# One decoder kernel on eight cores: exponentials reordered, the residual summed on TensorE in two layouts, the query split shared, statistics moved

## The chip, the cores and the metric

The kernel runs on all 8 cores of one Trainium2 chip; a batch element goes to two cores, and no core talks to another. The metric is the device time of the slowest core in microseconds (us). Engines are named as in the profile: PE is TensorE (PEld its weight loads), DVE is VectorE, ACT is ScalarE, POOL is GpSimd, SP is the engine that issues most DMAs.

## The reference

x is (4, 256, 128), the context (4, 1601, 128), with 16 heads of 8. Three residual steps follow each other:

```
x = x + self_attention(layernorm(x))      # causal; head 0 decides by a cumulated sum which keys every head drops
x = x + cross_attention(layernorm(x), ctx, ctx)   # 16 heads, 1601 keys, softmax, projection Wo
x = x + moe(layernorm(x))                 # 2 shared and 8 routed gated experts, the best two by router
layernorm(x) = (x - mean) / sqrt(var + 1e-5)
```

Each core owns 128 query rows.

## The kernel before

One function `build` writes the program of each engine in an order by hand; the engines meet at semaphores only (`wait_ge`, `then_inc`), and each engine runs its own list strictly in order. There is no planner. The work falls into a front (layer norms, self attention, projection, queries of the cross attention), a loop over eight pairs of heads, and a tail (last sums, output projection, experts).

**Minima and exponentials of the self attention.** The scores are kept negated in banks of PSUM: for the first key tile in two banks per half of the heads (`neg_bank[half]`), for the last keys in `late_bank` (both halves). DVE finds each row's minimum over the keys (`smin`, L1257), PE turns the minima (`turn_minima`, L696), a copy puts them into `sminT` (ACT for the first half, DVE at L1266 for the second), and PE subtracts them from the banks with selection matmuls of 16 rows (`less_minima`, L708). Decay terms (`less_decay`, L627) and dropped keys (`add_drop`, L634) are accumulated into the same banks by matmuls with identities. ACT then takes the exponentials (`self_exps`, L1071), three per half, in the order early bank 0, late bank, early bank 1. PE multiplies with the values (`self_sums`, L725), DVE copies the sums (L1251), PE turns them (L736).

**Projection and second layer norm.** DVE norms the sums (L1270, L1272), PE turns the rows (L779), ACT keeps them as `ycT` (L1082). PE multiplies with the projection whose columns are centred (`wp_c`, L787); DVE adds the centred input (L1310, `x1[:, 1]`), PE transposes (L790), ACT copies to `x1cT` (L1085), and PE multiplies with the query weights (L793). Beside it DVE squares and sums (L1313, `var2`), POOL raises to the power -1/2 (L503, `rstd2`). A second projection with the plain weights gives the uncentred residual `x1[:, 0]` (L791, L1316). Between these PE computes values of the cross attention (`cross_values`, L617), which ACT keeps (`keep_values`, L1038).

**Queries.** DVE scales and adds the bias (`q2`, L1321) and splits the result into three bf16 terms (L1324 to L1333); ACT spreads the terms into the slots of `q2_terms` (L1092), first 16 columns (the first pair, `PAIR`) and then the other 112; PE stacks them with identity matmuls (`stack_queries`, L806), DVE or ACT keep them as `Qx`.

**The loop.** The 1601 keys of each pair are covered by four sets. PE makes the scores of a set (`max_set`, L822), DVE reduces it to its maximum (L1341, 32 sets in all), joins four sets (L1347), POOL splits the joined maximum into two terms (L513, L515), PE stacks queries with maxima (`max_rows`, L832) and ACT keeps them (`Qm`, L1118). Then PE computes scores (L842), ACT the exponentials (L1134, L1137), PE the sums with the values (L894). PE's list runs in steps n, four to a pair: in step n it issues scores of step n, the set n + 7, the second head's scores where a step has them apart, and sums of earlier steps. Set n + 7 waits until DVE has taken the set n + 5. `keep_warm` are matmuls without use. Behind set `CENTRE_AFTER` (the ninth, index 8) DVE runs three instructions that centre the residual with its output bias (`x1b`, L1362 to L1366), whose result is read at L1373 in the tail. DVE's list goes on with the copy `yT` (L1352).

## Time and profile before

| what | us |
|---|---|
| median of 3 runs | 95.84 |
| lowest and highest run | 93.9, 95.98 |
| the profiled execution itself | 93.57 |
| its span on the slowest core (core 3; all cores 91.4 to 91.8, granted clock 1.00 on each) | 91.8 |
| busy in it: PE, DVE, ACT, POOL | 82.4, 67.7, 51.9, 21.4 |

The profile is one execution. Times in its rows are microseconds from the start of the span, durations likewise unless marked ns. The difference between the execution's own time and its span lies before the first and behind the last instruction. "Idle before" in square brackets is how long the engine stood still ahead of a row, and the arrow names what ended it.

### The profile page before, as it was taken

To read this page: it belongs to the slowest core of one execution; us is meant where nothing else is said; L and a number is where in the kernel's file an instruction comes from. 1 tells how busy PE (TensorE), PEld (TensorE's weight loads), DVE (VectorE), ACT (ScalarE), POOL (GpSimd) and SP (SyncE) were. 2 spreads that over 40 slices of the span, in tenths; PEclk is the share of its full clock that TensorE was granted. 3 is DMA by queue.
4 is the path that set the end of the run, shared out by engine and by line. 5 is a ranking of instruction groups with operands and counts; after the bars stand their busy time and mean duration, and the time that the engine had idled before them with its cause. 6 is when DMAs were issued, how large, how long until landed. Compare 5 with 4: busy or idle time off the path is not lost.

```text
span 91.8 us, 2669 instructions; the slowest of 8 cores (91.4 to 91.8 us)
## 1 busy us (share of the span) xinstructions
PE 82.4 (90%) x1070; PEld 49.6 (54%) x1070; DVE 67.7 (74%) x187; ACT 51.9 (57%) x115; POOL 21.4 (23%) x58
## 2 busy tenths in 40 slices
PE   5979899999999999689898999998999899979790
PEld 1314553556536878133356676665667686736270
DVE  5547899999949646699999999999999002285840
ACT  4025159800256135841797999999799958212850
POOL 6248799920000002004070610101010100012000
DMA  1989912659999980000000000000000000000000
GB/s 32 138 198 259 353 33 85 272 75 342 244 254 263 192 320 7 0 0 0 4 7 0 4 7 0 7 0 0 7 0 7 0 0 0 7 0 4 0 0 29
DMA packets 3308, 7.22 MB, mean 79 GB/s; under 512 B 480, under 2 KB 1504, under 8 KB 3296
## 3 DMA queue, kind: packets, MB, share of 16 engines
q1 hardware_dynamic: 2720, 5.82, 23.0%
q10 hardware_dynamic: 576, 1.24, 5.8%
q8 instruction: 8, 0.13, 0.6%
q14 instruction: 4, 0.03, 0.1%
HBM read 5.76 MB, written 1.30 MB: 77 GB/s over the span
## 4 chain that ended last, share of the span: by engine, by line
PE 48%; DVE 37%; issue 5%; DMA 3%; ACT 2%; POOL 2%; DVEq 0%; POOLq 0%
PE p_y L894 12%; DVE set_max L1341 12%; PE p_sc L842 9%; PE p_mx L822 4%; DVE top L1232 4%; DVE top L1230 3%; DMA xin<-in_x 3%; PE p_mx L596 2%; PE p_mx L905 2%; PE p_mx L617 2%; DVE raw L1257 2%; POOL rstd L458 1%; ACT probs L1134 1%; PE p_sc L993 1%; PE p_mx L894 1%
## 5 line engine op out<-in xcount | busy, mean ns | idle before, releaser
L1341 DVE TENSOR_REDUCE set_max<-p_mx 128x2 f32<-128x802 f32 x32 | 30.2, 986 | 1.0 <-PE p_mx L822 0.5
L1134 ACT ACTIVATE probs<-p_sc 128x512 f32<-128x512 f32 x48 | 27.0, 595 | 3.9 <-PE p_sc L842 3.1
L842 PE MATMUL p_sc<-Qm,Kx 64*128 64x128 bf16 (+1 forms) x208 | 14.4, 219 | 0.5 <-ACT probs L1134 0.4
L894 PE MATMUL p_y<-probs,Vx 128*32 128x128 f32 (+1 forms) x392 | 14.3, 270 | 0.0
L822 PE MATMUL p_mx<-Kx,Qx 64*128 64x401 bf16 x64 | 11.7, 334 | 1.7 <-DVE set_max L1341 1.0
L842 PEld LDWEIGHTS p_sc<-Qm,Kx 64*128 64x128 bf16 (+1 forms) x208 | 8.8, 95 | 6.7 <-ACT probs L1134 2.7
L894 PEld LDWEIGHTS p_y<-probs,Vx 128*32 128x32 f32 (+1 forms) x392 | 9.4, 109 | 2.5 <-ACT probs L1134 0.9
L513 POOL CAST q_terms<-xmax 128x2 bf16<-128x2 f32 x8 | 1.5, 192 | 29.7 <-DVE xmax L1347 29.7
L1031 ACT ACTIVATE k_part<-p_mx,col 128x1024 bf16<-128x1024 f32 (+1 forms) x6 | 5.2, 928 | 2.7 <-PE p_mx L559 2.5
L539 PE MATMUL p_mx<-warm 128*128 128x512 bf16 x14 | 5.8, 559 | 1.0 <-DVE warm L1198 1.0
L1257 DVE CUSTOM_DVE_ANT_0 raw<-p_mx,penalty 128x256 f32<-128x256 f32 x16 | 5.7, 419 | 0.0
L822 PEld LDWEIGHTS p_mx<-Kx,Qx 64*128 64x128 bf16 x64 | 3.6, 96 | 3.9 <-DVE set_max L1341 2.7
L1352 DVE COPY yT<-p_y 128x512 f32<-128x512 f32 (+1 forms) x2 | 1.2, 620 | 5.0 <-PE p_y L894 5.0
L539 PE MATMUL p_sc<-warm 128*128 128x512 bf16 x16 | 4.6, 382 | 0.0
L596 PE MATMUL p_mx<-k_sb,q_head 32*128 32x256 f32 x32 | 3.9, 398 | 0.4 <-DVE smin L1257 0.2
L503 POOL TENSOR_TENSOR rstd<-var,minus_half 128x1 f32<-128x1 f32 x1 | 0.6, 560 | 15.4 <-DVE var L1313 15.4
L596 PEld LDWEIGHTS p_mx<-k_sb,q_head 32*128 32x128 f32 x32 | 2.7, 184 | 1.8 <-issue 1.7
L539 PEld LDWEIGHTS p_mx<-warm 128*128 128x128 bf16 x14 | 1.8, 135 | 3.4 <-issue 2.2
L1059 ACT ACTIVATE sminT<-p_mx 16x128 bf16<-16x128 f32 x1 | 0.3, 266 | 5.8 <-PE p_mx L696 5.8
L1118 ACT ACTIVATE Qm<-p_sc 128x128 bf16<-128x128 f32 x8 | 2.2, 273 | 2.1 <-PE p_sc L832 2.1
L1137 ACT ACTIVATE probs<-p_sc 65x256 f32<-65x256 f32 x7 | 2.7, 379 | 0.9 <-PE p_sc L842 0.5
L559 PE MATMUL p_mx<-ctx_sb,w 128*128 128x512 f32 (+1 forms) x8 | 3.1, 516 | 0.0
(259 smaller groups left out, 153.1 us busy)
## 6 DMA issues: line engine op xcount, KB each, us to landing
scr_k<-k_part SPq DMA_DIRECT2D x3, 400.2 KB, 3.0
Kx<-scr_k ACTq DMA_DIRECT2D x3, 400.2 KB, 8.0
Kx<-scr_k SPq DMA_DIRECT2D x3, 400.2 KB, 9.3
w<-in_w_all SPq DMA_DIRECT2D x1, 960.0 KB, 9.1
ctx_sb<-in_ctxT SPq DMA_DIRECT2D x1, 512.0 KB, 7.3
mask<-in_masks SPq DMA_DIRECT2D x1, 358.0 KB, 5.6
rowb<-in_row_bias SPq DMA_DIRECT2D x1, 324.0 KB, 7.9
ctx_sb<-in_ctxT SPq DMA_DIRECT2D x1, 288.5 KB, 7.6
```

The lines of the kernel that those rows point to most:

```text
L539: pe.matmul(bank, warm[:], warm[:].unsqueeze(1).to_broadcast([P, QUAD, P]), start=True, stop=True)
L559: pe.matmul(p_mx[:, i, 0:n], w[:, W_XK:W_XK + C], ctx_sb[:, k0:k0 + n], start=True, stop=True).then_inc(kx_made, 1)
L596: mm = pe.matmul(raw_bank[g][:, s * T:(s + 1) * T], q_head[rows, 2 * half + s, :], k_sb[rows, :], start=True, stop=True)
L822: mm = pe.matmul(p_mx[:, 2 - 2 * (idx % 2) + s, 0:PIECE], Qx[rows, p, :], Kx[rows, p, PIECE_AT[u]:PIECE_AT[u] + PIECE], start=True, stop=True)
L842: return pe.matmul(sc_bank(unit(n, s))[0:keys, c0:c0 + OWN], Kx[rows, p, c * P:c * P + keys], Qm[rows, p, :], start=True, stop=True)
L894: mm = pe.matmul(y_bank[part][tile0:tile0 + VCOLS, y0 + q0:y0 + q0 + width], Vx[0:rows, v0:v0 + VCOLS], probs[0:rows, (2 * n + s) % PROBS, ...
L1031: nc.scalar.activation(k_part[:, part, k0:k1], p_mx[:].rearrange("p b n -> p (b n)")[:, k0:k1], ACT.Identity, bias=col[:, B_XK:B_XK + 1]). ...
L1134: nc.scalar.activation(probs[0:rows, e + s, 0:width], sc_bank(unit(n, s))[0:rows, 0:width], ACT.Exp).then_inc(bank_done, 1)
L1230: nc.vector.max(top8[:], src).then_inc(top_step, 1)
L1232: nc.vector.match_replace(top[:, r % 2, :], top8[:], src, TAKEN).then_inc(top_step, 1)
L1257: nc.vector.tensor_tensor_reduce(raw[:, h, :], raw_bank[pair % QUAD][:, s * T:(s + 1) * T], penalty[:], 1.0, HUGE, ALU.add, ALU.min, smin[ ...
L1341: nc.vector.tensor_reduce(set_max[:, p % 2, :, u:u + 1], p_mx[:, 2 - 2 * (idx % 2):4 - 2 * (idx % 2), 0:PIECE], AX.X, ALU.max).then_inc(se ...
```

## The change

Five edits, all of order and of the engine that does a thing; results are the same but for rounding.

1. For the second half of the heads, the minima are taken off the late bank first, and its exponential comes first; the decay and drop matmuls of the second early bank move from ahead of the minima to between them.
2. The centred residual is summed by PE: identity matmuls bring the centred input into PSUM in both layouts and the projection accumulates on it, rows in `p_s0` and transposed in `p_s1`. DVE copies the transposed one to `x1cT`. ACT squares the rows with a column more (it brings in the epsilon) and sums them to `var2`. The uncentred projection goes to `p_w`. Value products on PE are laid out anew around it.
3. DVE splits 16 columns of the queries only; POOL splits the other 112 in four instructions, and ACT spreads those behind its last value copy.
4. `x1b` is centred behind the last set instead of the ninth.
5. In the first steps of pairs 0 and 1 both heads' scores stand ahead of the set, and the two `keep_warm` matmuls of step 1 go.

```diff
@@ -116,7 +116,8 @@
 
 
 SETS_AHEAD = SETS + 3
-CENTRE_AFTER = 2 * SETS
+CENTRE_AFTER = NP * SETS - 1
+EVEN_PAIRS = 2
 KEEP_AFTER = SETS_AHEAD + STEPS * Y_PARTS[1][0] + 1
 
...
@@ -232,7 +233,7 @@
         yrow = {k: sb(k + "yrow", [P, C]) for k in "sx"}
         ycT = {k: sb(k + "ycT", [P, OWN]) for k in "sx"}
 
-        xb, x1 = sb("xb", [P, 2, C]), sb("x1", [P, 2, C])
+        xb, x1 = sb("xb", [P, 2, C + 1]), sb("x1", [P, C])
         wp_c = sb("wp_c", [P, C])
...
-        square = sb("square", [P, C])
+        square = sb("square", [P, C + 1])
...
+            nc.gpsimd.memset(xb[:, 1, C:], (C * EPS) ** 0.5).then_inc(pads_ready, 1)
             pool.wait_ge(var2_ready, 1)
             nc.gpsimd.tensor_tensor(rstd2[:], var2[:], minus_half[:, 0], ALU.pow).then_inc(rstd2_ready, 1)
+
+            pool.wait_ge(q2_kept, 1)
+            nc.gpsimd.tensor_copy(q2_part[:, 0, PAIR:], q2[:, PAIR:]).then_inc(q2_rest, 1)
+            pool.wait_ge(q2_rest, 1)
+            nc.gpsimd.tensor_tensor(q2[:, PAIR:], q2[:, PAIR:], q2_part[:, 0, PAIR:], ALU.subtract).then_inc(q2_rest, 1)
+            pool.wait_ge(q2_rest, 2)
+            nc.gpsimd.tensor_copy(q2_part[:, 1, PAIR:], q2[:, PAIR:]).then_inc(q2_rest, 1)
+            pool.wait_ge(q2_rest, 3)
+            nc.gpsimd.tensor_tensor(q2_part[:, 2, PAIR:], q2[:, PAIR:], q2_part[:, 1, PAIR:],
+                                    ALU.subtract).then_inc(q2_rest, 1)
...
                     pool.wait_ge(x1_ready, 1)
                     pool.wait_ge(bias_ready, 1)
-                    nc.gpsimd.tensor_tensor(x1b[:, 0], x1[:, 0], out_bias[:], ALU.add).then_inc(x1b_ready, 1)
+                    nc.gpsimd.tensor_tensor(x1b[:, 0], x1[:], out_bias[:], ALU.add).then_inc(x1b_ready, 1)
...
-            def ready_scores(half):
-                pe.wait_ge(sel_ready, 1)
-                pe.wait_ge(smin_kept, half + 1)
-                less_minima(half, range(0, 4), 0)
-                less_minima(half, range(0, 8), 1)
-                less_minima(half, range(4, 8), 0)
-
...
             turn_minima(0)
             add_drop(late_bank[:, 1], 1)
             pe.wait_ge(tiles_made, 3)
-            ready_scores(0)
+            pe.wait_ge(sel_ready, 1)
+            pe.wait_ge(smin_kept, 1)
+            less_minima(0, range(0, 4), 0)
+            less_minima(0, range(0, 8), 1)
+            less_minima(0, range(4, 8), 0)
 
             pe.wait_ge(smin_ready, 12)
             early_scores(1, (0, 2), True).then_inc(tiles_made, 1)
-            for bank in neg_bank[1]:
-                less_decay(bank, 0, False)
+            less_decay(neg_bank[1][0], 0, False)
             turn_minima(1)
             pe.wait_ge(tiles_made, 4)
             early_scores(1, (1, 3), False).then_inc(tiles_made, 1)
-            for bank in neg_bank[1]:
-                add_drop(bank, 0)
+            add_drop(neg_bank[1][0], 0)
             pe.wait_ge(tiles_made, 5)
             pe.wait_ge(sexp_ready, 3)
-            ready_scores(1)
+            pe.wait_ge(smin_kept, 2)
+            less_minima(1, range(0, 8), 1)
+            less_minima(1, range(0, 4), 0)
+            less_decay(neg_bank[1][1], 0, False)
+            add_drop(neg_bank[1][1], 0)
+            less_minima(1, range(4, 8), 0)
             pe.wait_ge(vs_ready, 1)
             self_sums(0)
...
             turn_rows("s", C)
             cross_values(0, slice(3, 4))
-            cross_values(1, slice(0, 1))
+            pe.wait_ge(xb_step, 3)
+            pe.wait_ge(pads_ready, 3)
+            pe.matmul(p_s0[:, 0:C + 1], ident[:], xb[:, 1], start=True, stop=False, skip_group_check=True)
+            pe.matmul(p_s1[:, C:C + OWN], xb[:, 1, 0:C], ident[:], start=True, stop=False, skip_group_check=True)
             pe.wait_ge(ycT_kept["s"], 1)
 
             pe.wait_ge(wp_ready, 1)
-            pe.matmul(p_s0[:, 0:C], ycT["s"][:], wp_c[:], start=True, stop=True).then_inc(proj_made["s"], 1)
-            cross_values(1, slice(1, 3))
-            pe.wait_ge(x1c_ready, 1)
-            pe.transpose(p_w[:, 0:OWN], x1[:, 1, :], ident[:]).then_inc(x1cT_made, 1)
-            pe.matmul(p_s0[:, C:2 * C], ycT["s"][:], w[:, W_PROJ:W_PROJ + C], start=True, stop=True).then_inc(proj_made["s"], 1)
+            pe.matmul(p_s0[:, 0:C], ycT["s"][:], wp_c[:], start=False, stop=True,
+                      skip_group_check=True).then_inc(proj_made["s"], 1)
+            pe.matmul(p_s1[:, C:C + OWN], wp_c[:], ycT["s"][:], start=False, stop=True,
+                      skip_group_check=True).then_inc(x1cT_made, 1)
+            pe.wait_ge(bias_ready, 1)
+            pe.matmul(p_w[:, 0:C], ycT["s"][:], w[:, W_PROJ:W_PROJ + C], start=True, stop=True).then_inc(proj_made["s"], 1)
+            cross_values(1, slice(0, 3))
             pe.wait_ge(x1cT_kept, 1)
             pe.matmul(p_s1[:, 0:C], x1cT[:], w[:, W_XQ:W_XQ + C], start=True, stop=True).then_inc(q2_made, 1)
             cross_values(1, slice(3, 4))
             pe.wait_ge(vx_kept, 1)
             cross_values(2)
-            pe.wait_ge(x1_ready, 1)
+            pe.wait_ge(var2_ready, 1)
             cross_values(3)
             keep_warm(p_mx[:, 2])
...
             max_set(2)
             pe.wait_ge(q2_spread, 5)
+            pe.wait_ge(x1_ready, 1)
             stack_queries(1)
             stack_queries(2)
             max_set(3)
...
                     apart(n, 0)
                 else:
                     scores(n)
+                even = apart and p < EVEN_PAIRS and i == 0
+                if even:
+                    apart(n, 1)
                 if n + SETS_AHEAD < NP * SETS:
                     max_set(n + SETS_AHEAD)
-                if apart:
+                if apart and not even:
                     apart(n, 1)
                 if i == STEPS - 2 and p < LAST:
...
-                if n < 2:
+                if n == 0:
                     keep_warm(p_y[:, :], 2)
...
-            def self_exps(half, n):
-
-                act.wait_ge(st_made, 3 * half + n + 1)
+            def self_exps(half, n, made):
+
+                act.wait_ge(st_made, made)
...
-            for half in range(2):
-                for n in range(3):
-                    self_exps(half, n)
+            for i, (half, n) in enumerate(((0, 0), (0, 1), (0, 2), (1, 1), (1, 0), (1, 2))):
+                self_exps(half, n, i + 1)
 
             act.wait_ge(bv_turned, 1)
             nc.scalar.activation(bv_wide[:], p_w[:, 0:P], ACT.Copy).then_inc(bv_ready, 1)
             act.wait_ge(const_step, 5)
             act.wait_ge(ycT_made["s"], 1)
             nc.scalar.activation(ycT["s"][:], p_y[:, 0:OWN], ACT.Copy).then_inc(ycT_kept["s"], 1)
+            act.wait_ge(proj_made["s"], 1)
+            nc.scalar.activation(square[:], p_s0[:, 0:C + 1], ACT.Square, scale=(D / C) ** 0.5,
+                                 accum_out=var2[:]).then_inc(var2_ready, 1)
             keep_values(0)
-            act.wait_ge(x1cT_made, 1)
-            nc.scalar.activation(x1cT[:], p_w[:, 0:OWN], ACT.Copy).then_inc(x1cT_kept, 1)
             keep_values(1)
             keep_values(2)
...
             spread(0, 0, PAIR)
             act.wait_ge(q2_split, 2)
             spread(1, 0, PAIR)
-            spread(0, PAIR, C)
-            spread(1, PAIR, C)
-            act.wait_ge(q2_split, 4)
-            spread(2, PAIR, C)
             keep_values(3)
+            for part in range(3):
+                act.wait_ge(q2_rest, (1, 3, 4)[part])
+                spread(part, PAIR, C)
...
             dve.wait_ge(xb_step, 3)
             dve.wait_ge(proj_made["s"], 1)
-            nc.vector.tensor_tensor(x1[:, 1], p_s0[:, 0:C], xb[:, 1], ALU.add).then_inc(x1c_ready, 1)
-
-            dve.wait_ge(x1c_ready, 1)
-            nc.vector.tensor_tensor_reduce(square[:], x1[:, 1], x1[:, 1], D / C, D * EPS, ALU.mult, ALU.add,
-                                           var2[:]).then_inc(var2_ready, 1)
+            dve.wait_ge(x1cT_made, 1)
+            nc.vector.tensor_copy(x1cT[:], p_s1[:, C:C + OWN]).then_inc(x1cT_kept, 1)
             dve.wait_ge(proj_made["s"], 2)
-            nc.vector.tensor_tensor(x1[:, 0], p_s0[:, C:2 * C], xb[:, 0], ALU.add).then_inc(x1_ready, 1)
+            nc.vector.tensor_tensor(x1[:], p_w[:, 0:C], xb[:, 0, 0:C], ALU.add).then_inc(x1_ready, 1)
 
             dve.wait_ge(bq_ready, 1)
             dve.wait_ge(q2_made, 1)
@@ -1321,16 +1338,15 @@
             nc.vector.scalar_tensor_tensor(out=q2[:], in0=p_s1[:, 0:C], scalar=rstd2[:], in1=bq_row[:], op0=ALU.mult,
                                            op1=ALU.add).then_inc(q2_kept, 1)
             dve.wait_ge(q2_kept, 1)
-            nc.vector.tensor_copy(q2_part[:, 0], q2[:]).then_inc(q2_split, 1)
+            nc.vector.tensor_copy(q2_part[:, 0, 0:PAIR], q2[:, 0:PAIR]).then_inc(q2_split, 1)
             dve.wait_ge(q2_split, 1)
-            nc.vector.tensor_tensor(q2[:], q2[:], q2_part[:, 0], ALU.subtract).then_inc(q2_step, 1)
+            nc.vector.tensor_tensor(q2[:, 0:PAIR], q2[:, 0:PAIR], q2_part[:, 0, 0:PAIR], ALU.subtract).then_inc(q2_step, 1)
             dve.wait_ge(q2_step, 1)
-            nc.vector.tensor_copy(q2_part[:, 1], q2[:]).then_inc(q2_split, 1)
+            nc.vector.tensor_copy(q2_part[:, 1, 0:PAIR], q2[:, 0:PAIR]).then_inc(q2_split, 1)
             dve.wait_ge(q2_split, 2)
             dve.wait_ge(terms_cleared, 1)
             nc.vector.tensor_tensor(q2_terms[:, 0:PAIR, Q_SLOTS[2][0]], q2[:, 0:PAIR], q2_part[:, 1, 0:PAIR],
                                     ALU.subtract).then_inc(q2_split, 1)
-            nc.vector.tensor_tensor(q2_part[:, 2, PAIR:], q2[:, PAIR:], q2_part[:, 1, PAIR:], ALU.subtract).then_inc(q2_split, 1)
 
             dve.wait_ge(qx_made, 1)
             nc.vector.tensor_copy(Qx[:, 0], stack_bank[0][:, 0:OWN]).then_inc(qx_dve, 1)
```

Left out are declarations, semaphore names and slices that only follow from the wider `xb` and `square`.

## Rows read from the trace of the kernel before

**Rows 1.** The page's chain that ended last, share of the span by engine

```profile
PE 48%; DVE 37%; issue 5%; DMA 3%; ACT 2%; POOL 2%; DVEq 0%; POOLq 0%
```

**Rows 2.** Timeline, minima: start, duration, engine, line, operation, out<-in, count [idle before]

```profile
25.67 1.04 PE L627 MATMUL p_mx<-neg_ident_bf,decay 128*128 128x512 bf16 x4
26.89 0.28 DVE L1266 CAST sminT<-p_mx 16x128 bf16<-16x128 f32 x1 [1.13 <-PE p_mx L696]
...
28.42 0.38 PE L708 MATMUL p_mx<-sminT,sel 16*128 16x128 bf16 x4
28.73 0.54 PE L725 MATMUL p_sc<-sprobsT,Vs 128*32 128x128 f32 x16
```

**Rows 3.** Timeline, projection and second layer norm

```profile
32.73 0.61 PE L617 MATMUL p_mx<-w,ctx_sb 128*128 128x128 f32 x4
...
33.31 0.49 PE L787 MATMUL p_sc<-wp_c,sycT 128*128 128x128 f32 x2
...
33.91 0.29 DVE L1310 TENSOR_TENSOR x<-p_sc,xb 128x128 f32<-128x128 f32 x1 [1.21 <-PE p_sc L787]
...
34.62 0.28 ACT L1085 ACTIVATE x1cT<-p_sc 128x128 f32<-128x128 f32 x1 [0.87 <-PE p_sc L790]
34.62 0.56 POOL L503 TENSOR_TENSOR rstd<-var,minus_half 128x1 f32<-128x1 f32 x1 [15.39 <-DVE var L1313]
...
34.95 0.49 PE L793 MATMUL p_sc<-w,x1cT 128*128 128x128 f32 x2
```

**Rows 4.** Timeline, query split on DVE, with an 8-column cast of earlier

```profile
25.39 0.17 DVE L1244 CAST smin_terms<-smin 128x8 bf16<-128x8 f32 x1
...
35.55 0.35 DVE L1321 SCALAR_TENSOR_TENSOR q<-p_sc,rstd,bq_row 128x128 f32<-128x128 f32 x1 [0.41 <-PE p_sc L793]
...
35.93 0.23 DVE L1324 CAST q_part<-q 128x128 bf16<-128x128 f32 x1
...
36.78 0.23 DVE L1331 TENSOR_TENSOR q_terms<-q,q_part 128x16 bf16<-128x16 f32 x1
...
37.17 0.22 PE L806 MATMUL p_y<-ident_bf,q_terms 128*128 128x128 bf16 x1 [0.18 <-DVE q_part L1333]
```

**Rows 5.** Timeline, POOL's additions of 128 columns, ACT's spreads, PE's later stacks

```profile
16.84 0.46 POOL L491 TENSOR_TENSOR xb<-xin,rowb 128x128 f32<-128x128 f32 x1
...
36.78 1.60 ACT L1092 ACTIVATE q_terms<-q_part 128x32 bf16<-128x32 bf16 x4 [0.16 <-DVE q_part L1328]
...
39.57 0.56 PE L806 MATMUL p_sc<-ident_bf,q_terms 128*128 128x128 bf16 x7
...
42.62 0.45 POOL L519 TENSOR_TENSOR x1b<-x,out_bias 128x128 f32<-128x128 f32 x1
```

**Rows 6.** Timeline of DVE in the loop

```profile
38.24 3.69 DVE L1341 TENSOR_REDUCE set_max<-p_mx 128x2 f32<-128x802 f32 x4 [0.53 <-PE p_mx L822]
...
42.05 3.68 DVE L1341 TENSOR_REDUCE set_max<-p_mx 128x2 f32<-128x802 f32 x4
...
46.75 0.28 DVE L1362 BATCH_NORM_STATS2 x1b_stats<-x1b 128x6 f32<-128x128 f32 x1
...
47.48 2.79 DVE L1341 TENSOR_REDUCE set_max<-p_mx 128x2 f32<-128x802 f32 x3
...
76.00 0.56 DVE L1352 COPY yT<-p_y 128x384 f32<-128x384 f32 x1 [4.96 <-PE p_y L894]
```

**Rows 7.** Timeline of ACT: the copies that begin a pair of heads (pairs 0, 1, 2, 4)

```profile
43.00 0.28 ACT L1118 ACTIVATE Qm<-p_sc 128x128 bf16<-128x128 f32 x1 [2.07 <-PE p_sc L832]
...
47.05 0.27 ACT L1118 ACTIVATE Qm<-p_sc 128x128 bf16<-128x128 f32 x1
...
51.72 0.27 ACT L1118 ACTIVATE Qm<-p_sc 128x128 bf16<-128x128 f32 x1
...
59.69 0.27 ACT L1118 ACTIVATE Qm<-p_sc 128x128 bf16<-128x128 f32 x1
```

**Rows 8.** Timeline of ACT: its only table load

```profile
1.19 1.28 ACT L1010 ACT_TABLE_LOAD   x1 [1.19 <-PEq L1521]
```

More of the change, by code:

```diff
@@ L338, in build @@
             {k: sem(n + k) for k in "sx"} for n in ("rden_ready_", "yrow_ready_", "ycT_made_", "ycT_kept_", "proj_made_"))
-        xb_step, wp_ready, x1c_ready, x1_ready = (sem(n) for n in ("xb_step", "wp_ready", "x1c_ready", "x1_ready"))
+        xb_step, wp_ready, x1_ready = (sem(n) for n in ("xb_step", "wp_ready", "x1_ready"))
         x1cT_made, x1cT_kept, var2_ready, rstd2_ready = (
             sem(n) for n in ("x1cT_made", "x1cT_kept", "var2_ready", "rstd2_ready"))
-        bq_ready, q2_made, q2_kept, q2_step, q2_split, q2_spread = (
-            sem(n) for n in ("bq_ready", "q2_made", "q2_kept", "q2_step", "q2_split", "q2_spread"))
+        bq_ready, q2_made, q2_kept, q2_step, q2_split, q2_rest, q2_spread = (
+            sem(n) for n in ("bq_ready", "q2_made", "q2_kept", "q2_step", "q2_split", "q2_rest", "q2_spread"))
         qx_made, qx_dve, qx_act = sem("qx_made"), sem("qx_dve"), sem("qx_act")
@@ L1287, in _ @@
             dve.wait_ge(xb_ready, 1)
-            nc.vector.bn_stats(xb_stats[:], xb[:, 0]).then_inc(xb_step, 1)
+            nc.vector.bn_stats(xb_stats[:], xb[:, 0, 0:C]).then_inc(xb_step, 1)
             dve.wait_ge(xb_step, 1)
@@ L1390, in _ @@
             dve.wait_ge(x2c_ready, 1)
-            nc.vector.tensor_tensor_reduce(square[:], x2[:, 1], x2[:, 1], 1.0 / C, EPS, ALU.mult, ALU.add,
+            nc.vector.tensor_tensor_reduce(square[:, 0:C], x2[:, 1], x2[:, 1], 1.0 / C, EPS, ALU.mult, ALU.add,
                                            var3[:]).then_inc(var3_ready, 1)
```

4 lines of the change are left out of this document (2 added, 2 removed).

## The prediction, made before the result was known

> **What bounds the kernel now.** I read the page's summary first [rows 1]: of the 91.8 us span TensorE (PE) holds 48% of the chain that ended last and VectorE (DVE) 37%, so each stage has to be read by itself. The program is a front (to about 38.2 us), a loop over eight head pairs (to about 78 us) and a tail. The change touches the end of the front and the start of the loop.
>
> In the timeline of the minima stage [rows 2] PE streams almost without a break from 25.67 to the first self sums at 28.73, while DVE's copy of `sminT` (26.89) waits 1.13 us for PE. In the projection and query stage [rows 3, 4] the chain is a relay, one instruction at a time: PE projection 33.31, DVE residual 33.91, a PE transpose, ACT copy 34.62, PE query product 34.95, DVE `q2` 35.55, split steps on DVE to 36.78, PE stacking 37.17, first key-set maximum 38.24. In the loop DVE's timeline [rows 6] shows sets at 0.90 us each (four in 3.69, three in 2.79) and 3.81 us a pair (38.24 to 42.05), with one hole: at 46.75, where the tenth set was due, the three centring instructions of `x1b` begin, and the set starts at 47.48. ACT's copies `Qm` mark the pairs [rows 7]: 43.00, 47.05, 51.72, so pairs of 4.05 and 4.67 us; the two behind (to 59.69) take 7.97, or 3.98 each, the even pace at which ACT and PE hand banks to each other.
>
> **The change, part by part.** The sum is made against the profiled execution, 93.57 us (span 91.8 and 1.8 around it). That execution lies 2.3 under the median of the three runs shown, 95.84, and near the lowest, 93.9.
>
> *Exponentials and minima.* Two `less_decay` matmuls and one `add_drop` of the second bank move behind the minima. The four decays of 25.67 stream at 0.22 each [rows 2], so the turn of the minima and with it `sminT` (26.89) come 0.44 earlier. That is worth something only if DVE's queue is what holds the self sums back, and PE has just as many matmuls to stream ahead of `self_sums(0)`. It also gets two more changes between 16-row selections and full-height weights; such a change costs about 0.09 in the rows (four L708 of 0.055 from 28.42 would end the stream at 28.64, and the sums issue at 28.73). No exponential is awaited: `self_sums(0)` needs those of the first half, and by the waits the later ones were done first. Ends: a gain of 0.44 (all of `sminT`'s lead), a loss of 0.36 (each change double the row's). I take a loss of 0.15, nearest to the PE rows, since PE is the stream that has no hole.
>
> *Residual in both layouts.* Removed: the DVE addition (33.91), the transpose, ACT's copy (34.62). Added: two identity matmuls, a second projection, a DVE copy. One fp32 product streams for 0.22 (two L617 products from 32.73, four records at 0.11). Ahead of the projection PE now has one value product and two residual ones: 32.73 + 3 x 0.22 = 33.39 against 33.31 before. The transposed projection issues at 33.61 and is done at 33.61 + 0.49 = 34.10 (the duration of L787); DVE copies from 34.21 to 34.50. But in order behind it on PE stand the third projection (33.83) and three value products instead of the former two, until 34.05 + 0.66 = 34.71. So the query product starts at about 34.74 instead of 34.95 and the gain is 0.21; without the fillers it would be 34.56, a gain of 0.39 (upper end), and nothing is the lower end. The squares move to ACT, which the trace doesn't show: between 0.28 (ACT's copy of that size) and 0.56 (twice that, if reading out the sum costs as much again); I take 0.3, its shape being the copy's. Then `var2` is there at 34.3 and POOL's power (0.56, as now) at 34.95, while `q2` waits for PE until 35.34; up to 0.4 more is hidden there. Behind the square on ACT wait the value copies and the first query spread.
>
> *Queries' split.* DVE now takes 16 columns. From `q2` to the third split step is 1.23 us (35.55 to 36.78); its first step of 0.38 stays, three follow at 0.20 (a 16-column operation is nearest to the 8-column cast of 0.17 [rows 4], and 0.03 lie between `q2`'s end and its successor in the first step): 0.98, a gain of 0.25. Together 0.46 at DVE. What is late next is ACT, which has to finish three value copies and two spreads (about 36.7); PE then stacks at 36.84 instead of 37.17. I take 0.33 for both parts together. POOL's four steps on 112 columns cost at most the 0.46 of its additions of 128 columns [rows 5], so under 2.0 with their waits: from 35.7 to 37.7 at the latest. ACT's three long spreads (with the short one 1.60 now, from 36.78 [rows 5]) follow the last value copy and end at about 38.8. Queued behind that wait on PE are the other stacks and set 3; before, PE came there at 39.57 [rows 5], because it first waits for the first set to be taken. So about 0.4 of cover, and 0.4 more until DVE starves. Cost nothing; with the cover gone, microsecond for microsecond.
>
> What the Trainium skill says on *GPSIMD Engine Reference*, Key points, speaks against this: POOL shares its SBUF interfaces with DVE and contends with DVE instructions that have two SBUF inputs or use both ports. The trace has one pair to weigh it by: an addition of 128x128 took 0.46 beside DVE's `top` operations, which read SBUF, and 0.45 beside the PSUM-reading sets [rows 5]; this shows nothing lost on POOL's side.
>
> *Statistics behind the last set.* The hole from 46.75 to 47.48 is 0.73 of DVE. Moved behind the last set its three instructions stand ahead of a copy at 76.00, before which DVE now sits idle for 4.96 us [rows 6]; that hides them, and the centred rows are read later still. Were the idle time gone, they would cost their 0.73 there.
>
> *Both heads ahead of the set, one warm pair fewer.* In pair 0 the second head's scores no longer stand behind a set that waits for DVE. Removed are two warm matmuls. Both feed the same pace, so I take the loop's start as one sum. `Qm` went from 43.00 to 51.72, 8.72 us in two pairs; without the hole two pairs go at ACT's and PE's pace: 7.97, a gain of 0.75. Upper end: DVE's pace, 2 x 3.81 = 7.62, a gain of 1.10. Lower end 0.3, if PE (which from pair 1 on has the sums) or ACT takes up most of the hole. From pair 2 on the work is the same, only earlier; the last `Qm` and the tail are shifted as a block.
>
> Sum: -0.15 + 0.33 + 0.75 = 0.93 us, so 93.57 - 0.93 = 92.6.
>
> **The rivals.**
> - *Everything adds up.* The minima's lead counts (0.44), the residual gives 0.39 and the split 0.25 in full, the loop starts at DVE's pace (1.10): 2.18 at most, typically 1.9, so 91.7. For it: DVE leads until the hole. Against: ACT's queue stands behind every query step.
> - *The hole was covered.* Taking the centring away only uncovers PE and ACT in pair 1, and the loop's start gives 0.3: 93.57 - 0.3 = 93.3. For it: pair 0 has no hole and still takes 4.05. Against: the pair with the hole, 4.67, is longer than each of the others by about what the hole lasts [rows 7].
> - *POOL slows DVE's split.* If the three short DVE steps doubled (0.17 to 0.34) and POOL's four ran with them, 0.5 would go: 93.1. By the rule cited above this is the outcome; the rows of POOL don't bear it out.
> - *Slower: a table.* ACT's only table load costs 1.28 us [rows 8] and serves copy, exponential and tanh. If `Square` were in none of these, a load ahead of it takes the power from 34.95 to 36.2 and `q2` from 35.34 to 36.3 (+0.95), and a second ahead of the loop's exponentials costs 1.28: 92.6 + 2.2 = 94.8. It decides as soon as the first load exists. The Trainium skill, *ScalarE: Activation LUTs*, Table sets: the hidden batching unit, says that cheap functions such as copy are in every set, which the single load here agrees with for the copy.
>
> **How the numbers follow.** Forecast 0.55; everything adds up 0.15; hole covered 0.17; POOL slows DVE 0.06; table 0.07. Under 2% (1.9 us) this kernel's change can't be told from none. Faster than that: the first rival, 0.15. Slower than that: most of the table's case with its own uncertainty on top, 0.05. Within: 0.80. The range: lowest 91.6 (0.9 from the front, 1.1 from the loop), while the bounds at the other side (front -0.2, loop 0.3) end at 93.5 on the footing of the profiled execution; a median like the one shown lies 2.3 higher, 95.84 - 0.93 = 94.9, and the range reaches there: 91.6 to 94.9.
>
> **What would show it.** `Qm` of pair 0 near 42.8, of pair 1 near 46.7, of pair 2 near 50.7, then pairs of 3.98 as before. No three centring rows between sets 8 and 9. The query product on PE right behind value products (fillers) and not behind its copy. The turn of the minima 0.44 earlier, but `self_sums(0)` no earlier. One table load. Wrong would be: a `self_sums(0)` clearly ahead of 28.7, a PE stack ahead of set 3 that waits for ACT's spreads, or a pair 1 still over 4.2 us.

## The result and the profile after

The changed kernel took 94.0 us in the median of 4 executions (93.08, 92.94, 94.88, 94.82), the kernel before 94.9 (95.98, 93.9, 95.84, 93.8). The ratio is 0.991, with an interval of 0.988 to 0.994: a small gain, inside 2%. The profiled execution of the changed kernel is the one of 93.08 us. Ratios here and below compare executions near each kernel's fastest (within 1.5%), so of the kernels that often lose a core's clock they hold mostly the executions that didn't; the medians hold all, and one execution in which a whole die ran slower is left out of my counts.

The page and the list of cores of the changed kernel, first its summary, the chain's shares and two cores:

```profile
span 91.3 us, 2679 instructions; the slowest of 8 cores (90.1 to 91.3 us)
...
PE 61%; DVE 21%; ACT 5%; issue 5%; DMA 3%; POOL 2%; DVEq 0%; POOLq 0%
...
core 3: 90.3 us, clock 1.000
...
core 7: 91.3 us, clock 1.000
```

Before, the cores stood at 91.4 to 91.8. Core by core, seven of the eight are 0.6 to 1.5 us shorter and core 7 only 0.2; the slowest of each execution differ by 0.5. Core 7 starts late, upstream of every edit. The timeline of PE on core 7 of the changed kernel (start, duration, instruction, count, [idle before]):

```profile
11.44 1.96 PE L571 MATMUL p_mx<-ctx_sb,w 128*128 128x512 f32 x4 [0.90 <-issue]
```

On core 3 the same product starts at 10.59 without that hole. Core 7's first raw minimum starts at 19.90, 1.34 behind the start of its `penalty` (18.56); the smallest such distance is 0.45. Such lateness was in most kernels, of either order (up to 1.09 in E1 and E6, 2.91 on one core of E4, 3.80 on one core of E9). So I read every stage as a distance from the first raw minimum (`raw`), and compare core with core. Undisturbed cores agree to 0.02 us:

| kernel | raw to first `ysT` copy | to `q2` | to first set | to `Qm` 0 | `Qm` 0 to 1 | `Qm` 0 to 2 | `Qm` 2 to 7 | `Qm` 7 to `logits` | `Qm` 7 to end |
|---|---|---|---|---|---|---|---|---|---|
| before | 10.20 | 6.21 | 2.69 | 4.76 | 4.05 | 8.72 | 20.32 | 11.93 | 17.33 |
| after | 10.41 | 5.92 | 2.70 | 4.75 | 3.83 | 7.97 or 8.11 | 20.27 | 11.57 | 16.97 |

(Each column runs from the start of one row to the start of the next named; "end" is the start of the final addition. Of the two values for `Qm` 0 to 2, four cores show each.) The change is therefore worth -0.21 at the minima, +0.29 to `q2`, 0.00 in the split, +0.75 (or +0.61) in the loop's start, +0.05 in the rest of the loop and +0.36 in the tail: 1.2 us (1.1 with the +0.61). Yet two of the four executions took 94.8 and 94.9. In these, single cores had a mean granted clock of 0.963 or 0.981 and spans of 91.8 to 93.1, the others 1.00 and at most 91.0. The experiments had to say whether that belongs to the change.

The loop in the changed kernel, ACT's and DVE's timelines on core 7, to be laid beside [rows 6, 7]:

```profile
43.67 0.28 ACT L1138 ACTIVATE Qm<-p_sc 128x128 bf16<-128x128 f32 x1 [2.07 <-PE p_sc L849]
...
47.50 0.27 ACT L1138 ACTIVATE Qm<-p_sc 128x128 bf16<-128x128 f32 x1
...
51.77 0.27 ACT L1138 ACTIVATE Qm<-p_sc 128x128 bf16<-128x128 f32 x1
...
70.95 0.28 DVE L1378 BATCH_NORM_STATS2 x1b_stats<-x1b 128x6 f32<-128x128 f32 x1
...
76.00 0.56 DVE L1368 COPY yT<-p_y 128x384 f32<-128x384 f32 x1 [4.23 <-PE p_y L911]
```

The statistics sit behind the last set, and DVE still idles 4.23 us before `yT` [rows 6: 4.96]; the 0.73 between is exactly their cost, hidden. Pair 0 lasts 3.83 instead of 4.05; pair 1 lasts 4.27 here and 4.14 on the cores with 7.97, instead of 4.67.

The relay into the queries on core 7, PE, ACT, DVE and POOL together, to be laid beside [rows 3, 4]:

```profile
34.36 0.41 PE L802 MATMUL p_sc<-wp_c,sycT 128*128 128x128 f32 x2
34.61 0.39 PE L804 MATMUL p_sc<-sycT,wp_c 128*128 128x128 f32 x2
34.81 0.28 ACT L1104 ACTIVATE square<-p_sc 128x129 f32<-128x129 f32 x1 [0.58 <-PE p_sc L802]
...
35.05 0.83 PE L629 MATMUL p_mx<-w,ctx_sb 128*128 128x128 f32 x6
35.13 0.29 DVE L1331 COPY x1cT<-p_sc 128x128 f32<-128x128 f32 x1 [1.46 <-PE p_sc L804]
...
35.73 0.39 PE L810 MATMUL p_sc<-w,x1cT 128*128 128x128 f32 x2
...
36.22 0.35 DVE L1338 SCALAR_TENSOR_TENSOR q<-p_sc,rstd,bq_row 128x128 f32<-128x128 f32 x1 [0.60 <-PE p_sc L810]
36.60 0.18 DVE L1341 CAST q_part<-q 128x16 bf16<-128x16 f32 x1
36.81 0.18 DVE L1343 TENSOR_TENSOR q<-q,q_part 128x16 f32<-128x16 f32 x1
36.99 0.40 POOL L510 TENSOR_TENSOR q<-q,q_part 128x112 f32<-128x112 f32 x1
37.02 0.40 DVE L1345 CAST q_part<-q 128x16 bf16<-128x16 f32 x1
```

The copy `x1cT` is there at 35.42, and the query product starts at 35.73: PE streams its value products (L629) until then. And in the last two lines DVE's second cast of 16 columns takes 0.40, the first took 0.18: it ends with POOL's subtraction.

### The profile page after: what moved, and what is told of

The parts are those of the page before. It is cut to its first block, busy times and chain, and to the rows that moved or that the text cites. A ratio compares the mean times of both kernels' runs of the same rounds, so it can differ in the third digit from the quotient of the medians.

```text
span 91.3 us, 2679 instructions; the slowest of 8 cores (90.1 to 91.3 us)
## 1 busy us (share of the span) xinstructions
PE 81.6 (89%) x1073; PEld 49.6 (54%) x1073; DVE 67.3 (74%) x184; ACT 51.9 (57%) x116; POOL 22.7 (25%) x63
## 4 chain that ended last, share of the span: by engine, by line
PE 61%; DVE 21%; ACT 5%; issue 5%; DMA 3%; POOL 2%; DVEq 0%; POOLq 0%
PE p_y L911 13%; DVE set_max L1357 10%; PE p_sc L859 10%; PE p_mx L839 4%; PE p_mx L608 4%; PE p_mx L571 3%; ACT k_part L1052 3%; DMA xin<-in_x 3%; PE p_mx L922 2%; PE p_mx L629 2%; POOL rstd L459 1%; ACT probs L1154 1%; PE p_mx L652 1%; PE p_sc L1014 1%; PE p_sc L849 1%
## 5 line engine op out<-in xcount | busy, mean ns | idle before, releaser
L859 PE MATMUL p_sc<-Qm,Kx 64*128 64x128 bf16 (+1 forms) x208 | 13.9, 219 | 1.1 <-ACT probs L1154 0.9
L505 POOL TENSOR_TENSOR rstd<-var,minus_half 128x1 f32<-128x1 f32 x1 | 0.6, 560 | 16.1 <-ACT square L1104 16.1
L542 POOL TENSOR_TENSOR rstd<-var,minus_half 128x1 f32<-128x1 f32 x1 | 0.6, 573 | 10.7 <-DVE var L1407 10.7
```

The lines of the kernel that those rows point to most:

```text
L859: return pe.matmul(sc_bank(unit(n, s))[0:keys, c0:c0 + OWN], Kx[rows, p, c * P:c * P + keys], Qm[rows, p, :], start=True, stop=True)
```

## Experiments

**Theory after the comparison**: the loop's start gains through centring and the two heads as forecast; POOL holds DVE in the split; the minima edit costs time; the tail's 0.36 has a cause that no edit names. **Rivals**: the gain in the loop is a shift of the same wait to another pair; the split has no gain because ACT's spreads are late; the slow executions are no work of the change; the tail gains through something in the diff.

**E1: on the kernel before, only the statistics moved.**

```diff
-CENTRE_AFTER = 2 * SETS
+CENTRE_AFTER = NP * SETS - 1
```

> The kernel before, with the centring of x1b behind the last set and nothing else of the change. Lengths are read between the same instructions on every core. Theory 'the hole was bare': the two pairs from the first Qm to the third fall from 8.72 us to about 8.0 to 8.1, nearly all of the gain of the whole change there (7.97 to 8.10). Rival 'the hole was covered, the loop start pays': they stay over 8.5. On the tail (last Qm to the final addition, 17.33 before, 16.97 after): if the centring's place is what shortened it, it is 16.97 here too; if it depends on how many instructions DVE has behind it, 17.33, since this kernel has as many as before.

Measured: `Qm` 0 to 2 fell from 8.72 to 8.07; the tail stayed at 17.33. So the hole was worth 0.65 by itself, and the tail's gain is not due to the statistics' place.

**E2: on the kernel before, only the loop's start** (both heads ahead of the set in pairs 0 and 1, one warm pair fewer).

```diff
+EVEN_PAIRS = 2
...
+                even = apart and p < EVEN_PAIRS and i == 0
+                if even:
+                    apart(n, 1)
...
-                if apart:
+                if apart and not even:
...
-                if n < 2:
+                if n == 0:
```

> The kernel before, with both heads' scores ahead of the set in pairs 0 and 1 and without the two warm matmuls of step 1; the centring stays behind the ninth set. Theory 'the hole was bare': the two pairs stay at 8.6 to 8.72, as DVE's hole still sets them; pair 0 falls from 4.05 to about 3.85 and pair 1 grows by as much. Rival: over half of the 0.75 is here, 8.3 or less.

Measured: pair 0 took 3.83, and `Qm` 0 to 2 took 8.50, 0.22 less and a little more than I expected. Alone the two parts give 0.65 and 0.22, together 0.75: at 7.97 the pairs have the pace of those behind them, and the last 0.12 is swallowed. On the cores that show 8.11, the two edits together give no more than E1 alone (8.07).

**E3: the changed kernel, POOL's first subtraction held back** until DVE's second cast is done.

```diff
+            pool.wait_ge(q2_split, 2)
             nc.gpsimd.tensor_tensor(q2[:, PAIR:], q2[:, PAIR:], q2_part[:, 0, PAIR:], ALU.subtract).then_inc(q2_rest, 1)
```

> The changed kernel, with one wait more: POOL's first subtraction of the query split waits until DVE has done its second cast. Theory 'POOL holds DVE's cast': that cast took 0.40 us while a POOL subtraction ran and ended with it, where the first took 0.18; now it takes 0.18, and from q2 to the first set it is about 2.5 instead of 2.70. Rival 'the cast is slow by itself' (an in-place operand or its successor's wait): 0.40 and 2.70 again. Should ACT be the one that PE waits for, the cast is short and the length stays at 2.6 to 2.7.

Measured: `q2` to the first set took 2.47 instead of 2.70. The timeline of core 3, DVE, POOL and PE:

```profile
36.02 0.17 DVE L1346 CAST q_part<-q 128x16 bf16<-128x16 f32 x1
...
36.34 0.40 POOL L511 TENSOR_TENSOR q<-q,q_part 128x112 f32<-128x112 f32 x1 [0.43 <-DVE q_part L1346]
...
36.62 0.22 PE L824 MATMUL p_y<-ident_bf,q_terms 128*128 128x128 bf16 x1
```

The cast is back at 0.17, so the 0.23 was POOL's. ACT's spreads, the rival, were not what held the set.

**E6: the changed kernel, the whole split on DVE.** POOL's four instructions are out, and DVE's go over 128 columns:

```diff
-            nc.gpsimd.tensor_copy(q2_part[:, 0, PAIR:], q2[:, PAIR:]).then_inc(q2_rest, 1)
...
-                                    ALU.subtract).then_inc(q2_rest, 1)
```

> The changed kernel with the whole query split on DVE and ACT's spreads in the order of before. Theory 'the share on POOL shortened DVE's steps and lost it again to the held cast': from q2 to the first set about 2.70, as with the split (2.70) and as before (2.69), while the variant in which POOL waits has 2.47. Rival 'ACT, not DVE, sets this stretch': about 2.5 here too. From the first set to the first Qm 4.76 in either case, as ACT's later spreads have slack.

Measured: 2.69, the same as the split on two engines. What POOL takes off DVE it gives back by holding it.

**E7: the changed kernel, the last value products behind the query product.**

```diff
-            cross_values(1, slice(0, 3))
+            cross_values(1, slice(0, 2))
...
-            cross_values(1, slice(3, 4))
+            cross_values(1, slice(2, 4))
```

> The changed kernel with one of the three value products that stand ahead of the query product moved behind it. Theory of the forecast, 'the fillers set the query product': in the changed kernel its copy of x1cT is done about 0.25 before PE takes the product up; one product less is 0.22 less, so from the first copy of self sums to q2 5.70 to 5.75 instead of 5.92, if the square and the power are in time (they ended 0.4 before q2). Rival: 5.92, because q2 then waits for rstd2 or PE for the copy.

Measured: `ysT` to `q2` took 5.77 instead of 5.92. On core 3 the query product now starts at 34.58, right behind DVE's copy of `x1cT` (34.20 to 34.49), so no more is to be had here. The forecast had named the fillers as the query product's releaser, and they were.

**E5: the changed kernel with the minima and exponentials as before.** The rest of the change stays.

```diff
-            less_decay(neg_bank[1][0], 0, False)
+            for bank in neg_bank[1]:
+                less_decay(bank, 0, False)
...
-            less_minima(1, range(0, 8), 1)
             less_minima(1, range(0, 4), 0)
-            less_decay(neg_bank[1][1], 0, False)
-            add_drop(neg_bank[1][1], 0)
+            less_minima(1, range(0, 8), 1)
             less_minima(1, range(4, 8), 0)
```

(`add_drop` and the order of the exponentials go back likewise.)

> The changed kernel with the order of the second half's minima and exponentials as before (decays and drops of both banks ahead of the minima, first early bank first). Theory 'two more changes between selections and full-height weights cost PE 0.10 each': from the first raw minimum to the first copy of self sums 10.20 again instead of 10.41. Rival 'the earlier sminT pays somewhere behind': that length shrinks but the next one, to q2 (5.92 now), grows by as much, so that the sum of 16.32 stays.

Measured: `raw` to `ysT` 10.20, all else as in the changed kernel; 92.4 us in its one execution.

**E4 and E8: the tail.** Three short writes of one column into a buffer that nothing reads, on DVE, behind the last set and so ahead of the tail, once in the changed kernel (E4) and once in the kernel before (E8):

```diff
+            for i in range(3):
+                nc.vector.memset(spare[:, i:i + 1], 0.0)
             keep_sums(1)
```

> The changed kernel, with three one-column memsets on DVE in its idle stretch behind the last set (4 us long), so that DVE has as many instructions in front of the tail as before the change. Theory 'the stall of 0.35 us ahead of the logits hangs on the place of an instruction in DVE's list': the tail from the last Qm to the final addition goes from 16.97 back to about 17.3, with all of it right ahead of the logits. Rival 'it hangs on something else of the change' (the wider tiles, the banks, the centring's place): it stays at 16.97.

> The kernel before, with the same three one-column memsets on DVE behind the last set. If the stall ahead of the logits sits at one fixed place of DVE's instruction list, three more instructions shift that place to another instruction: the tail goes from 17.33 to about 16.97, or the stall shows elsewhere. If instead any list at least as long as that of before has it, the tail stays at 17.33. Everything ahead of the tail as before (10.20, 6.21, 2.69, 8.72).

Measured: E4 lost the tail's gain (`Qm` 7 to the end 17.33), and E8, the kernel before with three *more* instructions, got it (16.96). The timeline on core 3, before first, then the changed kernel (both with the PE product that `logits` reads), then E4, then E8:

```profile
82.70 0.71 PE L975 MATMUL p_mx<-w,x2cT 128*128 128x264 f32 x2 [0.37 <-ACT x2cT L1149]
...
83.98 0.23 DVE L1407 SCALAR_TENSOR_TENSOR logits<-p_mx,rstd,rowb 128x8 f32<-128x8 f32 x1 [0.85 <-PE p_mx L975]
```

```profile
81.73 0.71 PE L996 MATMUL p_mx<-w,x2cT 128*128 128x264 f32 x2 [0.37 <-ACT x2cT L1169]
...
82.65 0.23 DVE L1423 SCALAR_TENSOR_TENSOR logits<-p_mx,rstd,rowb 128x8 f32<-128x8 f32 x1 [0.49 <-PE p_mx L996]
```

```profile
83.08 0.23 DVE L1426 SCALAR_TENSOR_TENSOR logits<-p_mx,rstd,rowb 128x8 f32<-128x8 f32 x1 [0.85 <-PE p_mx L997]
```

```profile
83.35 0.23 DVE L1410 SCALAR_TENSOR_TENSOR logits<-p_mx,rstd,rowb 128x8 f32<-128x8 f32 x1 [0.49 <-PE p_mx L976]
```

The idle time in the brackets ends with PE in all four, yet is 0.85 or 0.49. PE's product starts 1.28 ahead of `logits` before (82.70) and 0.92 ahead of it in the changed kernel (81.73), with the same 0.71 of duration. So the 0.36 are DVE's own, ahead of one instruction, and go with how many instructions stand ahead of it on DVE: the page of the profile counts 187 in all before and 184 in the changed kernel; E4 has 187, E8 190.

**E11 and E12: the same with two and with five writes**, in the changed kernel (`range(2)`, `range(5)`).

> The changed kernel with two instead of three memsets on DVE behind the last set. Nought, and three more than before's list, had a tail of 16.97, three had 17.33. If the stall needs a certain instruction (the one ahead of which the list is cut) to be the one that waits for PE, two give 16.97 or a part of the stall; if a range of lengths has it, 17.33.

> The same with five memsets, between three (17.33) and six (which the kernel before with three more corresponds to, 16.97). One certain place: 16.97. A range that three and five share: 17.33.

Measured: E12 (189) has a tail of 16.97, E11 (186) 17.06. DVE's timeline on core 3 in E11:

```profile
82.76 0.23 DVE L1426 SCALAR_TENSOR_TENSOR logits<-p_mx,rstd,rowb 128x8 f32<-128x8 f32 x1 [0.49 <-PE p_mx L997]
83.17 0.18 DVE L1429 MAX8 best<-logits 128x8 f32<-128x14 f32 x1 [0.18 <-DVE logits L1426]
```

With one instruction fewer than in E4 the pause sits one instruction later, behind `logits`, and only 0.18 of it shows. So it belongs to a place in DVE's list, not to an operation. With the counts on either side (184, 185 in E6, 189, 190) the tail shows none of it; it may then be hidden in another wait. What the chip does at that place no run shows.

**E10: the changed kernel again, and E9: three things mended**, that is E5's order, E3's wait and E7's product order in one kernel, side by side.

> The changed kernel itself, to read it against the kernel before and the mended one on one chip. The stage lengths give 1.1 to 1.25 us a core; if the slowest core has its context no later than before's, 0.987 of before; if the lateness of the first raw minimum (0.46 us behind the penalty at best, up to 2.9 seen) falls on some core each time, in both kernels alike, 0.987 too, and only a kernel-dependent lateness gives 0.99 or more.

> The changed kernel with three edits at once: minima and exponentials in the order of before, POOL's first subtraction waiting for DVE's second cast, one value product behind the query product. If the stages add, from raw minimum to self sums 10.20, to q2 5.77, to the first set 2.47, and the rest as in the changed kernel (7.97 or 8.11, 20.27, 16.97): 0.58 less than the changed kernel on every core, so about 92.4 in runs and 0.980 to 0.984 of before. Rival 'a gain ahead of q2 is eaten by ACT's value copies': q2 to the first set 2.6 or more, and 0.4 in all.

Measured: the changed kernel 94.75 in the median of 12 executions, with a ratio of 0.993 (0.989 to 0.998) among those near its fastest, where I had expected 0.987; E9 91.86 in the median of 7, ratio 0.980 (0.977 to 0.983), the fastest kernel of the study. The kernel before, 16 executions beside them, had a median of 93.7. E9's split took 2.60, not 2.47: on its core 3 DVE's cast is at 0.17 (35.69), but PE comes to the first stack only at 36.42, behind its value products and a warm matmul of 36.18. By the stages the two kernels differ by 0.21 + 0.15 + 0.10 = 0.46, yet their medians by 2.9. The list of cores shows where the rest is: in 8 of 11 of E10's executions single cores had a granted clock of 0.963 to 0.982 and spans of 91.7 to 93.3, while the others had 1.00 and mostly 90.1 to 90.7. The three without took 92.53, 92.58 and 92.66, which is 1.1 under 93.7, the median of the 24 executions of the kernel before in which no core lost clock; the stages gave 1.2. The eight with it took 93.5 to 95.05. Over all 15 executions of the changed kernel the median is 94.7, against 93.75 over 29 of the kernel before: **the change gains 1.1 us where the clock holds, and in 10 of these 15 executions it does not hold**.

**E13: the kernel before with the minima edit alone; E14: E5 again, timed.** If the edit costs the clock, it must do so without the rest of the change, and the rest without it must not.

```diff
-            ready_scores(1)
+            pe.wait_ge(smin_kept, 2)
+            less_minima(1, range(0, 8), 1)
+            less_minima(1, range(0, 4), 0)
+            less_decay(neg_bank[1][1], 0, False)
+            add_drop(neg_bank[1][1], 0)
+            less_minima(1, range(4, 8), 0)
```

(With the loops over `neg_bank[1]` ahead of it cut to the first bank, and the exponentials in the changed order.)

> The kernel before with the minima edit alone. Theory 'this edit invites the clock drop': first raw minimum to self sums 10.41 on undisturbed cores, everything else as before, so 0.2 us slower there (1.002 of before), and a core with a mean granted clock under 0.99 in about half of the executions or more. Rival 'chance, or another part of the change': 2 of 16 executions as in the kernel before.

> The changed kernel without the minima edit (as e5), timed. The stages give 1.46 us a core against before: 0.984 to 0.986. Theory: a core under 0.99 in at most a fifth of the executions (before had 2 of 16, the mended kernel 2 of 7). Rival 'another part of the change brings the drops': as often as in the changed kernel (9 of 12).

Measured: E13 96.2, ratio **1.022** (1.016 to 1.028), with the stage at 10.41; a core lost clock in 6 of 6 executions. E14 92.3, ratio **0.983** (0.980 to 0.986), in 0 of 6. The list of cores of E13:

```profile
core 1: 91.6 us, clock 1.000
core 2: 94.4 us, clock 0.964
```

and the stretches of its core 2 (length, busy time of PE, PEld, DVE, ACT, POOL with counts, granted clock, DMA share, GB/s):

```profile
26.00:27.00 1.00, 1.00 (x7) 0.48 (x6) 0.62 (x3) 0.28 (x1) 0.00 (x0) 1.00 0.84 253
27.00:28.00 1.00, 1.00 (x14) 0.62 (x13) 0.89 (x5) 0.33 (x1) 0.00 (x0) 0.71 1.07 339
28.00:29.00 1.00, 1.00 (x4) 0.27 (x3) 0.78 (x4) 0.76 (x2) 0.00 (x0) 0.50 0.87 167
...
33.00:34.00 1.00, 1.00 (x24) 0.80 (x15) 0.47 (x2) 0.00 (x0) 0.00 (x0) 0.50 0.95 329
34.00:36.00 2.00, 1.99 (x16) 1.77 (x14) 0.86 (x4) 0.47 (x3) 0.00 (x0) 0.94 0.50 196
```

PE is busy in every one of these, and the clock still goes from 1.00 to 0.50 (the 1.2 GHz level) between 27 and 28 us and stays there to about 34. On core 3 of the kernel before, PE is as busy between 26 and 29 us, and the clock stays at 1.00. PE's timeline on core 2 of E13:

```profile
25.55 0.60 PE L627 MATMUL p_mx<-neg_ident_bf,decay 128*128 128x512 bf16 x2
...
28.00 1.03 PE L627 MATMUL p_mx<-neg_ident_bf,decay 128*128 128x512 bf16 x2
...
29.92 0.87 PE L725 MATMUL p_sc<-sprobsT,Vs 128*32 128x128 f32 x16
```

Two decays stand ahead of the minima, where [rows 2] has four (x4 at 25.67); once the clock has fallen, two decays take 1.03 instead of 0.60, and the self sums 0.87 instead of 0.54.

The traces hold nine cores that lost clock in this way, in seven kernels with the changed place of the decays (the changed kernel again, E3, E4, E6, E7, E11, E13). In all nine the clock falls between 27 and 28 us and is back between 31 and 35. Two further cores lost it otherwise: core 0 of E4 and core 6 of E9, which has the old order. Their PE stood idle for 0.77 and 1.78 us ahead of the first cross-key product, the clock fell right behind that, and the minima stage had its full speed (10.41 and 10.19). Core 7 of the changed kernel idled for 0.90 there and kept its clock, so the idle time alone doesn't decide it. The list of stretches for core 6 of E9:

```profile
11.00:12.00 1.00, 0.00 (x0) 0.00 (x0) 0.86 (x4) 0.00 (x0) 0.90 (x3) 1.00 0.78 267
12.00:13.00 1.00, 0.65 (x2) 0.44 (x3) 0.93 (x4) 0.00 (x0) 0.86 (x3) 1.00 0.60 220
13.00:14.00 1.00, 1.00 (x3) 0.39 (x2) 0.93 (x4) 0.00 (x0) 1.00 (x2) 0.54 0.19 66
14.00:15.00 1.00, 1.00 (x2) 0.34 (x1) 0.93 (x4) 0.00 (x0) 1.00 (x2) 0.50 0.01 4
```

So there are two kinds of loss: one behind an idle PE, in either order, and one in the minima stage, which no trace of the old order shows.

**E15: the changed kernel, the second early bank's decays and its drop back ahead of the minima, the decays behind the turn.** The order of the minima themselves, late bank first, stays the changed one.

```diff
             less_decay(neg_bank[1][0], 0, False)
             turn_minima(1)
+            less_decay(neg_bank[1][1], 0, False)
...
             add_drop(neg_bank[1][0], 0)
+            add_drop(neg_bank[1][1], 0)
...
-            less_decay(neg_bank[1][1], 0, False)
-            add_drop(neg_bank[1][1], 0)
             less_minima(1, range(4, 8), 0)
```

> The changed kernel with the second bank's decays straight behind the turn of the minima and its drop ahead of them, so that the late bank's exponential is still first and sminT still early, but no wide matmul stands between the selections. Theory '0.10 for each change between selections and full-height weights': 10.20 instead of 10.41 from raw minimum to self sums. On the drops: if they come from the wide matmuls missing ahead of the minima, few (a fifth at most); if from the late bank's minima going first, half or more.

Measured: 92.5, ratio 0.985 (0.981 to 0.989), clock lost in 1 of 6; the stage took 10.31, where I had expected 10.20. PE's timeline shows the 0.10 that is left, the kernel before on core 3 first (its four decays start at 25.67 [rows 2]), then E15 on core 3:

```profile
26.63 0.22 PE L696 MATMUL p_mx<-ident_bf,smin_terms 128*16 128x128 bf16 x1
```

```profile
25.54 0.60 PE L639 MATMUL p_mx<-neg_ident_bf,decay 128*128 128x512 bf16 x2
26.07 0.22 PE L708 MATMUL p_mx<-ident_bf,smin_terms 128*16 128x128 bf16 x1
26.23 0.60 PE L639 MATMUL p_mx<-neg_ident_bf,decay 128*128 128x512 bf16 x2
26.76 0.70 PE L652 MATMUL p_mx<-q_head,k_sb 32*128 32x256 f32 x4
```

Four decays in one group take 0.96 to the product behind them, two groups of two take 0.53 each, 1.06 together. From the drops to the self sums both kernels need the same 1.31 to 1.32, so the order of the selections costs nothing.

Over all kernels: with the decays and the drop between the minima, some core lost clock (mean below 0.99) in 21 of 27 executions (2 of 4 and 8 of 11 of the changed kernel, 6 of 6 of E13, 5 of 5 of E3, E4, E6, E7 and E11, 0 of 1 of E12); with them in the old place in 7 of 46 (5 of 29 before, 2 of 7 of E9, none of E1, E2, E5, E8, E14). So the place of these three wide matmuls, and not the order of the minima, brings the lost clock. Two limits: six executions of E15 with one loss are few, though the other place had 21 in 27; and only profiled executions have a trace, so the counts may hold losses of the other kind on either side. Why the clock falls there with PE busy stays open.

## Why the prediction was right and wrong

The step that failed is the size of the change. It was summed on the wrong footing, and one term, the clock, was put at nothing without a reason. The time lies in the range and the class is the forecast one (no change that can be told), but the point, 92.6, is 1.4 us under the median of 94.0, and 3.4% under the 95.84 shown for the kernel before, where 0.9% was measured. Its own ratio, 92.6 to 93.57, is 0.990, close to the 0.991; and where no core lost clock the changed kernel took 92.5 to 93.1. That nearness holds errors that cancel (the split 0.12 too high, the tail 0.36 too low, the minima near, the queries 0.08 too low), so it is in part luck, and it leaves out the clock, which decides most executions.

- **Exponentials and minima: failed.** I took a loss of 0.15, and where the clock holds it was 0.21 (E5, E13). That part was right in kind: the turn came 0.44 earlier (7.05 behind `raw` instead of 7.49), the self sums gained nothing by it, and each group more of matmuls cost PE 0.10 (two more in the changed kernel, one in E15); my own row of 0.09 for each gives 0.18. But the term left out the clock. The edit alone makes the kernel 2.2% slower (E13), and without it the rest is 1.7% faster (E14). PE is "the stream that has no hole" here, I wrote, and so I counted matmuls only by their time. Where the four wide decays [rows 2] stand also decides whether the clock holds, and a full PE did not protect it.
- **Residual in both layouts: mechanism right, size near.** The query product waited for the fillers, as forecast. The stage gave 0.29 to 0.30 where I had 0.21; the whole part can give 0.44 (E7), where I had 0.39. ACT's square was forecast at 0.3: with the reading of the sum (0.28 and 0.20, overlapping) it took 0.37, hidden behind PE.
- **Queries' split: failed.** The sum took 0.12 for it beside the 0.21; it gave 0.00. The case "POOL slows DVE's split", at 0.06, was the true one, but for one step and not three. The Trainium skill, *GPSIMD Engine Reference*, Key points, says that POOL shares its SBUF interfaces with DVE and contends with DVE instructions in a 2-port mode or with two SBUF inputs. The trace agrees in that one DVE step lost 0.23 beside POOL; that step was a cast with one input, whose mode the trace doesn't show, and the subtraction with two SBUF inputs kept its 0.18. My row of evidence was POOL's time beside DVE, and the question was DVE's time beside POOL.
- **The hole and the loop's start: right, on half of the cores.** Forecast 7.97 for `Qm` 0 to 2, measured 7.97 on half of the cores and 8.11 on the others, where pair 1 took 4.27, over the 4.2 that I had named as a sign of being wrong. What puts a core in either half stays open: the same core showed either in different kernels. E1 and E2 divide it: 0.65 and 0.22. The rival "hole covered" is out.
- **The tail "as a block": failed.** It got 0.36 shorter, through nothing but DVE's shorter list (E4, E8). It is real in this binary, and no property of the change.
- **The table: right.** One load of ACT's tables, as before; `Square` brought none.
- **The footing: failed.** Three shown runs had 95.84 as their median, and I summed against an execution of 93.57 and put only the range, not the point, on the median's. Read against that median, the point of 92.6 promises 3.24 us, although the sum of the parts was 0.93; measured were 0.9 between the medians. Over 29 executions the kernel before has a median of 93.75, and all of its times above 94.5 are executions in which one core lost clock (0.980 to 0.982, once 0.964; five of 29). The two high runs of the three shown have no clocks beside them, but their 95.84 and 95.98 lie just there, so a core that lost clock is likely, and I passed over them. Of which kind that loss was is not shown; the one trace of the old order with a loss (E9) has it behind an idle PE, and not in the minima.

Open: why the clock falls in the minima stage, why a group more of matmuls costs PE 0.10, and what DVE does at the place of its pause.

## What to carry over

A slowest-of-eight time is decided by the worst core of each execution. Read single cores' granted clock in all executions before and after, and where in the span it fell, and time an edit of PE's order often enough to see it, even where PE shows no idle time. Moving work to POOL paid here only where it didn't run beside the DVE steps it was to relieve (2.47 against 2.70): look at the *other* engine's durations. And before a gain of some tenths is put down to an edit, put some instructions that do nothing into the same list.

## What the hardware showed

- **A clock lost within a full stretch.** With three wide matmuls (128x512) taken from ahead of the minima, the granted clock of single cores went from 1.00 to 0.50 at 27 to 28 us (nine traced cores); some core's mean fell below 0.99 in 21 of 27 executions, against 7 of 46, and such cores took 1.2 to 3.0 us longer than the others of their execution. From 25 us to the fall PE's records were without a hole.
- **A clock lost behind an idle PE**: on core 6 of E9 PE did nothing from 11 to 12 us, and the clock was at 0.50 from about 13 to 16.
- **DVE held by POOL**: a cast of 128x16 took 0.40 instead of 0.17 beside POOL's subtraction of 0.40; DVE's own subtraction, which overlapped POOL's cast (0.28) for 0.10, stayed at 0.18. In E3 DVE's third step (36.23, 0.23) had begun ahead of POOL's subtraction (36.34, 0.40), and neither grew.
- **A pause in DVE's list**: 0.36 ahead of `logits` with 187 instructions, 0.18 behind it with 186, none seen there with 184, 185, 189 or 190.
- **A group more costs**: four 128x512 decays in one group took 0.96 to PE's next product, two groups of two 0.53 each.
- **Late starts**: a core's first cross-key product can start 0.85 late (11.44 against 10.59), and in one case its first raw minimum by 3.8, in kernels of either order.
